# Joining two products of x into one 512-column matmul job per node tile, with x^T and A^T loaded in contiguous chunks

**Profiler page.** The page is one execution under the profiler, slowest core; times in us unless marked ns, Lnnn a source line. Parts: engine busy times, 40 slices in busy tenths (PEclk is TensorE's granted clock), DMA queues, the critical chain, the costliest instruction groups (busy, mean ns, idle before and its releaser), DMA issues.

```text
span 267.6 us, 4197 instructions; the slowest of 8 cores (263.2 to 267.6 us)
## 1 busy us (share of the span) xinstructions
PE 251.6 (94%) x1656; PEld 232.0 (87%) x1656; DVE 153.4 (57%) x407; ACT 82.0 (31%) x173; POOL 28.4 (11%) x38
## 2 busy tenths in 40 slices
PE   2799999989598999999999999999999999999993
PEld 2699999868598998888899999998888988899993
DVE  2377479899678845425886258888324511143434
ACT  4469204247002431112555105021127411150000
POOL 0000000000000000002144120142910000000120
PEclk9999999999689999999999999999999999999999
DMA  5999999600002000000000000000000000000112
GB/s 145 220 308 315 303 312 337 213 4 0 0 0 81 1 0 2 0 2 0 0 0 2 1 2 0 2 0 0 2 0 0 2 0 0 1 2 0 43 40 78
DMA packets 9556, 16.21 MB, mean 61 GB/s; under 512 B 960, under 2 KB 4672, under 8 KB 9536
## 3 DMA queue, kind: packets, MB, share of 16 engines
q1 hardware_dynamic: 9536, 15.94, 19.4%
HBM read 14.89 MB, written 1.05 MB: 60 GB/s over the span
## 4 chain that ended last, share of the span: by engine, by line
PE 78%; DVE 14%; DMA 3%; issue 2%; ACT 1%; SPq 1%; DVEq 0%; ACTq 0%
PE banks L453 59%; PE banks L663 6%; DMA xT_raw<-xT_dram 3%; PE banks L585 2%; PE banks L586 2%; PE banks L667 2%; DVE stats L989 2%; PE banks L518 1%; PE banks L520 1%; PE banks L519 1%; DVE slab L959 1%; DVE xres L1021 1%; PE banks L639 1%; DVE P_lo L937 1%; DVE stage L1095 1%
## 5 line engine op out<-in xcount | busy, mean ns | idle before, releaser
L453 PE MATMUL banks<-A_hi,slab 128*128 128x512 f32 x128 | 40.0, 391 | 0.1
L453 PEld LDWEIGHTS banks<-A_hi,slab 128*128 128x128 f32 x128 | 24.0, 188 | 5.4 <-DVE slab L937 0.3
L453 PE MATMUL banks<-W_hi,Q_hi 128*128 128x256 f32 x64 | 21.2, 332 | 6.5 <-DVE Q_lo L1062 5.0
L453 PE MATMUL banks<-A_lo,slab 128*128 128x512 f32 x64 | 24.9, 389 | 0.0
L760 ACT ACTIVATE std<-mv,eps 128x2 f32<-128x2 f32 (+2 forms) x24 | 7.1, 295 | 53.1 <-DVE mv L999 53.0
L453 PE MATMUL banks<-slab,A_hi 128*128 128x256 f32 x128 | 23.1, 283 | 0.0
L1410 POOL TENSOR_SCALAR stage<-stage,negm,rstd 128x512 f32<-128x512 f32 x8 | 6.2, 774 | 137.1 <-DVE rstd L1014 137.1
L453 PEld LDWEIGHTS banks<-W_hi,Q_hi 128*128 128x128 f32 x64 | 14.3, 223 | 7.1 <-DVE Q_lo L1062 5.0
L453 PE MATMUL banks<-W_lo,Q_hi 128*128 128x256 f32 x64 | 20.1, 315 | 0.0
L453 PE MATMUL banks<-W_hi,Q_lo 128*128 128x256 f32 x64 | 20.1, 314 | 0.0
L453 PEld LDWEIGHTS banks<-slab,A_hi 128*128 128x128 f32 x128 | 20.0, 192 | 0.0
(11 more groups left out here) (155 smaller groups left out, 673.9 us busy)
## 6 DMA issues: line engine op xcount, KB each, us to landing
A_raw<-adjT_dram SPq DMA_DIRECT2D x16, 256.0 KB, 10.9
slab_raw<-adj_dram SPq DMA_DIRECT2D x8, 512.0 KB, 14.2
W_raw<-weights_dram SPq DMA_DIRECT2D x9, 256.0 KB, 14.0
xres<-x_dram SPq DMA_DIRECT2D x1, 1024.0 KB, 15.6
xT_raw<-xT_dram SPq DMA_DIRECT2D x3, 256.0 KB, 7.8
out_dram<-xres SPq DMA_DIRECT2D x3, 256.0 KB, 2.1
rows_sb<-rows_dram SPq DMA_DIRECT2D x1, 640.0 KB, 10.1
ytmp<-diag_dram SPq DMA_DIRECT2D x1, 512.0 KB, 7.3
```

The lines of the kernel that those rows point to most:

```text
L453: mm = nc.tensor.matmul(o, s, v, start=(start and i == 0), stop=(stop and i == len(passes) - 1), skip_group_check=True)
```

**Starting point.**

| what | us |
| --- | --- |
| median of 3 runs | 268.21 |
| lowest, highest | 266.5, 269.02 |
| profiled execution, device time | 269.35 |
| its span, slowest core (4) | 267.6 |
| spans of the other cores | 263.2 to 266.3 |
| TensorE busy, slowest core | 251.6 (94%) |
| VectorE busy | 153.4 (57%) |
| ScalarE busy | 82.0 (31%) |

**Reference program.**

```python
# first layer; W is 256 x 512
deg = jnp.sum(adj, axis=-1, keepdims=True)
agg = jnp.einsum('bij,bjf->bif', adj, x) / jnp.maximum(deg, EPS)
cat = jnp.concatenate([x, agg], axis=2)
out = relu(jnp.einsum('bnf,of->bno', cat, W))
x = _layernorm(x + out)
# then L1 (normalised GCN), L2 (hypergraph, hidden width 512), L3 (three GCN layers),
# each as x = _layernorm(x + layer(x, adj))
```

**Modification.** The two parts of the first weight are stored side by side, one chunk of 128 rows (features) by 512 columns (W_agg, W_x) for each half f of the features. One job `SX` per node tile makes both products, with six 512-column matmuls in place of twelve 256-column ones. The first matmul waits for the high parts alone. ScalarE reads each pair of banks twice, for the `XW` half and for the high part of `S0`. In DRAM, x^T is stored as four contiguous chunks and A^T as sixteen. The order of loads is the first half chunk of x^T, both weight chunks, then the rest of x^T and A^T.

```diff
-    job(*(("S0", g) for g in PAIRS))
-    job(*(("XW", g) for g in PAIRS))
+    job(*(("SX", t) for t in range(NT)))
...
-            sp.dma_start(raw_weight(W_L0)[:, 0:F], weights[W_L0][:, 0:F]).then_inc(w_first_in, 16)
-            sp.dma_start(xT_raw[:, 0:F], xT[:, 0:F]).then_inc(xt_first_in, 16)
-            sp.dma_start(raw_weight(W_L0)[:, F:HALF], weights[W_L0][:, F:HALF]).then_inc(w_full[W_L0], 16)
-            sp.dma_start(xT_raw[:, F:HALF], xT[:, F:HALF]).then_inc(xt_full[0], 16)
+            sp.dma_start(xT_raw[:, 0:F], xT[0][:, 0:F]).then_inc(xt_first_in, 16)
+            load_weight(W_L0)
+            load_weight(W_L0 + 1)
+            sp.dma_start(xT_raw[:, F:HALF], xT[0][:, F:HALF]).then_inc(xt_full[0], 16)
             for q in range(1, 4):
-                load_xT(q)
-            load_weight(W_L0 + 1)
+                sp.dma_start(xT_raw[:, q * HALF:(q + 1) * HALF], xT[q]).then_inc(xt_full[q], 16)
             for h, m in ADJ:
-                sp.dma_start(adj_chunk(A_raw, h, m), adjT[P * m:P * (m + 1), HALF * h:HALF * (h + 1)]).then_inc(adjT_full[h, m], 16)
+                sp.dma_start(adj_chunk(A_raw, h, m), adjT[NT * h + m]).then_inc(adjT_full[h, m], 16)
...
-            for g in PAIRS:
-                if g > 0:
-                    pe.wait_ge(xt_split.sem, xt_split.at(g))
-                support(("S0", g), Q_hi, Q_lo, lambda f: wpair(W_L0, f))
-            pe.wait_ge(w_split, W_ORDER.index(W_L0 + 1) + 1)
-            for g in PAIRS:
-                support(("XW", g), Q_hi, Q_lo, lambda f: wpair(W_L0 + 1, f))
+            def both_supports(t):
+
+                o = psum(("SX", t))
+                for f in range(FC):
+                    x_hi, x_lo = fm(Q_hi, Q_lo, t, f)
+                    w_hi, w_lo = weight(W_L0, f, HALF)
+                    if t == 0:
+                        pe.wait_ge(w_hi_done, f + 1)
+                    nc.tensor.matmul(o, x_hi, w_hi, start=f == 0, stop=False, skip_group_check=True)
+                    if t == 0:
+                        pe.wait_ge(first_split, 1)
+                    nc.tensor.matmul(o, x_lo, w_hi, start=False, stop=False, skip_group_check=True)
+                    if t == 0:
+                        pe.wait_ge(w_split, f + 1)
+                    mm = nc.tensor.matmul(o, x_hi, w_lo, start=False, stop=f == FC - 1, skip_group_check=True)
+                mm.then_inc(bank_done.sem, bank_done.one(("SX", t)))
+
+            pe.wait_ge(first_hi, 1)
+            for t in range(NT):
+                if t == 1 or t > 1 and t % 2 == 0:
+                    pe.wait_ge(xt_split.sem, xt_split.at(t // 2))
+                both_supports(t)
+            pe.wait_ge(const_made, 3)
             for t in range(4):
+                pe.wait_ge(split_ready.sem, split_ready.at(("S0", t // 2)))
                 open_bank(("L0", t))
...
+            split_weight(W_L0 + 1)
             for q in range(4):
                 split_xT(q)
...
             for g in PAIRS:
-                hi_job(("S0", g), tiles_of(P_hi, 2 * g, 2))
-                if g == 0:
-                    split_weight(W_L0 + 1)
-                else:
-                    refill(0, g - 1)
-            refill(0, len(PAIRS) - 1)
-            for g in PAIRS:
-                refill(0, len(PAIRS) + g)
-                copy_xw(g)
+                act.wait_ge(bank_done.sem, bank_done.at(("SX", 2 * g + 1)))
+                nc.scalar.copy(split_tiles(stage[:, 2 * F * g:2 * F * (g + 1)]), features_of(g, 1)).then_inc(xw_copied.sem, xw_copied.one(g))
+                hi(("S0", g), tiles_of(P_hi, 2 * g, 2), features_of(g, 0))
+                refill(0, g)
+            for m in range(len(PAIRS), NT):
+                refill(0, m)
...
-    weights = [chunk(w0_agg), chunk(w0_x)]
+    weights = [np.concatenate([w0_agg[P * f:P * (f + 1)], w0_x[P * f:P * (f + 1)]], axis=1) for f in range(FC)]
...
-            "xT": x[b].reshape(NT, P, FC, P).transpose(3, 0, 2, 1).reshape(P, NT * F),
+            "xT": x[b].reshape(4, 2, P, FC, P).transpose(0, 4, 1, 3, 2).reshape(4, P, HALF),
             "adj": adj[b],
-            "adjT": adj[b].T,
+            "adjT": adj[b].T.reshape(NT, P, 2, HALF).transpose(2, 0, 1, 3).reshape(2 * NT, P, HALF),
```

More of the change, by code:

```diff
@@ L292, in build @@
         x_in, diag_in, diag_added, diag_back, w_made, stored = (sem(n) for n in ("x_in", "diag_in", "diag_added", "diag_back", "w_made", "stored"))
-        w_first_in, xt_first_in, first_hi, first_split = (sem(n) for n in ("w_first_in", "xt_first_in", "first_hi", "first_split"))
+        xt_first_in, first_hi, first_split = (sem(n) for n in ("xt_first_in", "first_hi", "first_split"))
         dve_step = sem("dve_step")
@@ L303, in reader @@
                 return split_ready, (kind, 2 * g + 1)
-            if kind == "XW":
-                return xw_copied, g
+            if kind == "SX":
+                return xw_copied, g // 2
             if kind in ("L1", "L2"):
@@ L362, in last_columns, with features_of @@
             return banks[:, HALF * first:HALF * (first + len(labels))].rearrange("p (k c) -> p k c", k=len(labels))[:, :, F]
+        def features_of(g, part):
+            i = place["SX", 2 * g]
+            return banks[:, HALF * i:HALF * (i + 2)].rearrange("p (t c) -> p t c", t=2)[:, :, F * part:F * (part + 1)]
         def job_result(label):
             if label[0] == "S0":
-                return split_tiles(psum(label))
+                return features_of(label[1], 0)
             if len(label) == 2:
@@ L404, in load_weight @@
                 sp.dma_start(raw_weight(i), weights[i]).then_inc(w_full[i], 16)
-            def load_xT(q):
-                sp.dma_start(xT_raw[:, q * HALF:(q + 1) * HALF], xT[:, q * HALF:(q + 1) * HALF]).then_inc(xt_full[q], 16)
-            sp.dma_start(raw_weight(W_L0)[:, 0:F], weights[W_L0][:, 0:F]).then_inc(w_first_in, 16)
-            sp.dma_start(xT_raw[:, 0:F], xT[:, 0:F]).then_inc(xt_first_in, 16)
-            sp.dma_start(raw_weight(W_L0)[:, F:HALF], weights[W_L0][:, F:HALF]).then_inc(w_full[W_L0], 16)
-            sp.dma_start(xT_raw[:, F:HALF], xT[:, F:HALF]).then_inc(xt_full[0], 16)
+            sp.dma_start(xT_raw[:, 0:F], xT[0][:, 0:F]).then_inc(xt_first_in, 16)
+            load_weight(W_L0)
+            load_weight(W_L0 + 1)
+            sp.dma_start(xT_raw[:, F:HALF], xT[0][:, F:HALF]).then_inc(xt_full[0], 16)
             for q in range(1, 4):
-                load_xT(q)
-            load_weight(W_L0 + 1)
+                sp.dma_start(xT_raw[:, q * HALF:(q + 1) * HALF], xT[q]).then_inc(xt_full[q], 16)
             for h, m in ADJ:
-                sp.dma_start(adj_chunk(A_raw, h, m), adjT[P * m:P * (m + 1), HALF * h:HALF * (h + 1)]).then_inc(adjT_full[h, m], 16)
+                sp.dma_start(adj_chunk(A_raw, h, m), adjT[NT * h + m]).then_inc(adjT_full[h, m], 16)
             sp.dma_start(xres[:].rearrange("p (t c) -> p t c", t=NT), x.rearrange("(t p) c -> p t c", p=P)).then_inc(x_in, 16)
@@ L487, in support @@
                     for f in range(FC):
[L488 to L495, removed]
                         last = i == 1 and f == FC - 1
@@ L534, in beta_rows @@
                 mm.then_inc(bank_done.sem, bank_done.one(label))
-            for g in PAIRS:
-                if g > 0:
-                    pe.wait_ge(xt_split.sem, xt_split.at(g))
-                support(("S0", g), Q_hi, Q_lo, lambda f: wpair(W_L0, f))
-            pe.wait_ge(w_split, W_ORDER.index(W_L0 + 1) + 1)
-            for g in PAIRS:
-                support(("XW", g), Q_hi, Q_lo, lambda f: wpair(W_L0 + 1, f))
+            def both_supports(t):
[19 more added lines that the diff above has]
+            pe.wait_ge(const_made, 3)
             for t in range(4):
+                pe.wait_ge(split_ready.sem, split_ready.at(("S0", t // 2)))
                 open_bank(("L0", t))
-            pe.wait_ge(const_made, 3)
             for m in range(NT):
@@ L770, in split_weight @@
                 else:
-                    c = F if i == W_L0 else 0
-                    ins = nc.scalar.copy(W_hi[:, i * HALF + c:(i + 1) * HALF], raw_weight(i)[:, c:HALF])
+                    ins = nc.scalar.copy(W_hi[:, i * HALF:(i + 1) * HALF], raw_weight(i))
                 ins.then_inc(w_hi_done, 1)
@@ L777, in _ @@
             nc.scalar.activation(warm[:], ones[:], ACT.Sqrt, bias=eps[:])
-            act.wait_ge(w_first_in, 16)
-            nc.scalar.copy(W_hi[:, 0:F], raw_weight(W_L0)[:, 0:F]).then_inc(first_hi, 1)
             act.wait_ge(xt_first_in, 16)
@@ L782, in _ @@
             split_weight(W_L0)
+            split_weight(W_L0 + 1)
             for q in range(4):
                 split_xT(q)
-            def copy_xw(g):
-                act.wait_ge(bank_done.sem, bank_done.at(("XW", g)))
-                nc.scalar.copy(stage[:, 2 * F * g:2 * F * (g + 1)], psum(("XW", g))).then_inc(xw_copied.sem, xw_copied.one(g))
             for g in PAIRS:
-                hi_job(("S0", g), tiles_of(P_hi, 2 * g, 2))
-                if g == 0:
```

(17 more changed lines are left out.)

**Forecast.** The start was taken as bound by the landing of x^T and TensorE's low rate. Saving 3.5 to 5 us on the slowest core gives a span of about 262.8 us, plus 1.75 us above it: 264.6 us, range 262.4 to 267.6.

**Outcome.** The edit saved 0.56% of the run time.

The kernel after takes 266.19 us (median of 12 runs, 265.48 to 266.85), the kernel before 268.25 us in the same comparison (12 runs, from 266.5 us). The ratio is 0.9944, with a 95% interval of 0.9919 to 0.9969: faster by 0.56%, which is 1.5 us, while the two medians lie 2.06 us apart. Some executions of the kernel before were disturbed (273.94 us in this comparison, up to 279.91 us in the next one) and are left out of every ratio, though not of the medians. The forecast was 264.6 us in a range of 262.4 to 267.6 us, so the time lies inside the range, but the gain is 0.56% where 1.3% (3.6 us) was forecast, and it falls under "within 1%", which had been given 0.33. The profiled execution took 266.85 us, the most of the 12; its slowest core is core 1.

A forecast was written before the change was run, and what follows sets the result against it.

The forecast's parts named there:

- within 1%: Whole kernel: the case that the time changes by no more than 1% either way, chance 0.33.
- the x^T stall and the end of the stage: First stage: TensorE stalls up to 1 us for x^T, and the stage ends at 18.5 to 20 us.
- from the start of the next stage to the slowest core's span: After the first stage: 3.5 to 5 us less on the slowest core stays saved, span about 262.8 us.
- the start: First x^T chunk: low-rate tiles of 2.6 us bridge about 5 to 10 us, fast rate from about 10 us.
- the mechanism: Kernel start: each x^T tile feeds twice the work at once, bridging the stall; fast rate from about 10 us.

**Why the prediction had the direction and missed the size.**

**What caused the outcome.** The slowest core of the kernel before waited for x^T, twice, before half of the first products was done: 1.5 us in all. TensorE there ran 72 of its 96 matmuls only from 12.3 us, the first 24 of these at half rate (an estimate of 24 x (0.21 - 0.12) = 2.2 us more), and reached the next stage at 23.3 us. The one other core of that execution that was as late (23.0 us) had a single wait for x^T of 2.6 us. In the kernel after no core waits for x^T, and the latest reaches the next stage at 20.2 us. In time that is 268.25 against 266.19 us. Either half of the change brings about this time: the contiguous chunks alone took 266.62 us (they raise the mean DMA rate of 6 to 9 us from 162 to 252 GB/s, so that x^T lands earlier, though some cores still wait for it, by up to 1.6 us), and the change without them, which is the joined jobs with their order of loads, took 266.27 us (x^T lands as late as before, but each landed tile holds twice the work). Put together they remove the same stall once.

**Nearly right: the x^T stall and the end of the stage.** The forecast put the start of the next stage at 18.5 to 20 us on every core; it came at 18.9 to 20.2 us. It also said that no load behind it would take the early start back before 69.91 us, and none did: that stretch of matmuls began 2.8 us earlier, and the span fell by 2.6 us. What it left out is a fall of the clock that took back 0.4 us, told below.

**Wrong, and the step that failed: from the start of the next stage to the slowest core's span.** The forecast took 3.5 to 5 us off the slowest core and gave its new span as 262.8 us; that span measured 265.0 us in the profiled execution, 2.2 us more (and 1.6 us more on the median, 266.19 - 1.75 = 264.4 us). By its own sum the span would be 262.6 to 264.1 us, so 262.8 us lies at the low end. It lies near what another core gives: I took core 2 of the kernel before as the model for the slowest core after, which gives 263.2 - 20.0 = 243.2 us from the first matmul of the next stage to the end, and the prediction gives no reason for it. The slowest core before had 267.6 - 23.3 = 244.3 us, and the slowest core after 265.0 - 20.1 = 244.9 us. This term was 1.7 us too small, in two pieces.

First, every core waits 3.0 us for VectorE near 64 us, and then the granted clock stands at 0.50 for a time that differs between cores: not at all on the fastest core (260.6 us), about 3.4 us on core 2 in both kernels, and about 6.9 us on the slowest core (a granted clock of 0.81, 0.50 and 0.83 in the 4 us windows from 64 us on, that is (0.76 + 2.0 + 0.68) / 0.5). The slowest core before had this longest kind too (0.60 and 0.55 in the 4 us windows from 68 us on). From the end of the wait to the end of the span these three kinds took 260.6 - 65.4 = 195.2, 263.5 - 66.8 = 196.7 and 265.0 - 67.1 = 197.9 us. Four of the eight cores after had the longest kind. The metric is the slowest of eight cores, so it mostly meets that kind, and a core of the middle kind was the wrong model by 1.2 us. (In 9 of the 12 runs the slowest core had a mean clock of 0.987 or less; in the profiled run the longest kind has 0.986 or less.) Thirteen dummy matmuls in that wait removed the fall on every core of both kernels and took 1.9 and 1.8 us off the medians (266.19 to 264.25 us, and 268.25 to 266.41 us, each pair from two comparisons), which shows that this wait is what the low clock and its cost come from.

Secondly, on this core and on core 0 of the same die the clock was at 0.81 for about 3.5 us from 20 us on (windows of the slowest core after; columns: window, length, busy us of each engine with its count, granted clock PEclk, share of DMA time, GB/s):

```profile
20.00:22.00 2.00, 2.00 (x17) 1.95 (x16) 0.58 (x1) 1.69 (x4) 0.00 (x0) 0.81 1.05 385
22.00:24.00 2.00, 2.00 (x18) 2.00 (x17) 2.00 (x5) 2.00 (x5) 0.00 (x0) 0.87 1.06 341
```

These two cores took 47.0 us from the start of the stage to the end of the wait near 64 us, where the six others took 46.6 us: 0.4 us.

**Mis-sized: the start.** I took TensorE to begin at about 5 us, as before, and to reach the full rate at about 10 us. It began at 6.1 us on the slowest core, because its first matmul now needs a weight chunk of 256 KB and a cast of 0.63 us instead of half of each, and its last slow matmul started at 11.6 us. (The 2.6 us for a tile at the low rate were right, but from an unrounded distance, 12 x 0.213, and not from 12 x 0.21.) The next stage started at 20.1 us there, where the middle of the forecast was 19.3 us: 0.8 us. With 1.7 us for the rest it accounts for the difference between 262.5 (19.3 + 243.2, near the 262.8 of the forecast) and 265.0 us. Eleven dummy matmuls ahead of the first real one brought this start to 17.7 to 18.4 us and the time to 264.29 us, which shows that the low rate is what now limits it.

**Half right: the mechanism.** I argued that the join pays by bringing the full rate earlier. With eight dummy matmuls that occupy the array from 1.5 us on, the kernel before did not gain (268.07 us, ratio 1.0019): the wait for x^T remained, 2.9 us at its longest on the slowest core, and there the clock fell again behind it. So an earlier rate is of no use while the stall stands, and the stall is what the change has to remove. The forecast also held that core 2 of the kernel before had come to its full rate early because its gaps were shorter than those of the slowest core. They were not (timeline: start us, us, what, [idle before <-releaser]; the slowest core, core 4, and then core 2):

```profile
8.54 0.58 PE L453 MATMUL banks<-W_hi,Q_hi 128*128 128x256 f32 x1 [0.63 <-DVE Q_lo L954]
12.32 0.58 PE L453 MATMUL banks<-W_hi,Q_hi 128*128 128x256 f32 x1 [0.85 <-DVE Q_lo L954]
```

```profile
6.38 0.58 PE L453 MATMUL banks<-W_hi,Q_hi 128*128 128x256 f32 x1 [0.73 <-DVE W_lo L1053]
12.79 0.38 PE L453 MATMUL banks<-W_hi,Q_hi 128*128 128x256 f32 x1 [0.97 <-DVE Q_lo L954]
```

Core 2 waited a little longer, and yet its last slow matmul started at 9.1 us, between its two gaps, where that of core 4 started at 17.4 us. Why the rate came so late on core 4 stays open. The contiguous chunks the prediction passed over, and they alone would have brought the time to 266.62 us.

The Trainium skill, "TensorE: Matmul & The Clock Gate", Part 1, says that the half rate is the array's resting state and that activity releases it, at a moment that varies from run to run. The trace agrees, as far as one execution can: the last slow matmul started between 9.5 and 12.6 us on eight cores with the same program, whose first matmuls started at 4.6 to 6.3 us. The same part tells of a limit of 13/16 of the clock for a whole die under dense matmuls on three or more of its cores. Here 0.81 was granted for about 3.5 us at 20 us on two of the four cores of die 0, and on no other core at that time. This agrees in the level but not in how long it holds or how many cores show it.

**What to carry to other kernels.**

Ask of a stalled start how much work each landed piece of data allows: giving it more work, or bringing it earlier, can each be enough, and then the two gains don't add. The metric of a program on many cores is that of its unluckiest core, so a forecast should take each term from the slowest kind that comes often, and not from a core that happened to go well; look at the granted clock behind every wait of a few microseconds. Dummy matmuls that raise TensorE's rate pay where real work follows them without a break; ahead of a stall for data they gained nothing.

**What was unexpected of the hardware.**

- The same DMA time moved twice the bytes: 162 GB/s before and 323 GB/s after, as means of eight cores between 6 and 9 us, at a mean DMA share of 0.91 and 1.01. The pieces for each partition of x^T and A^T were 2 KB in both, but for the halves of the first x^T chunk; their places in DRAM differed (x^T 8 KB and A^T 4 KB apart, or one behind the other), and so did the order of the loads. The layout alone gave 252 GB/s, so that part of the rise is shown to be the layout's; the other parts of the change alone gave 205 GB/s. The Trainium skill, "DMA: Bandwidth & Descriptors", section "Latency and other measured facts", tells of lower rates for rows that lie a large power of two apart, from 512 KB on, and advises contiguous tiles; the direction agrees here at 4 and 8 KB, but whether it is the same mechanism no run here shows.
- The granted clock of the windows reads 1.00 in the first 12 us, though 512-column matmuls start 0.43 us apart, half the later rate. At the start the rate has to be read from the distance of the matmuls, not from that column.
- One wait of 3.0 us had three different prices on the cores of one execution: 195.2, 196.7 or 197.9 us from its end to the end of the span.
